# The first layer norm folded into the projections' weights and results, and the last convolution pass's results left in the features' tile

**Profile.** One profiled execution on the slowest core, in us unless ns is written; L12 is line 12 of the kernel. 1 busy time (PEld: TensorE's weight loads), 2 busy tenths in 40 slices (PEclk: granted clock), 3 DMA queues, 4 the chain that ended last, 5 costly groups with the idle time before them and its releaser, 6 DMA issues. The chain is left out here.

```text
span 1763.6 us, 43023 instructions
## 1 busy us (share of the span) xinstructions
PE 1541.0 (87%) x13365; PEld 1239.7 (70%) x13366; DVE 938.8 (53%) x2944; ACT 825.6 (47%) x1586; POOL 775.9 (44%) x1190
## 2 busy tenths in 40 slices
PE   8679998999276579999999879999999972999999
PEld 5468998999265447787788745555655542999998
DVE  4781434234278824455555647777777772333333
ACT  7675533643175333333333145766766641444443
POOL 0351432333254467766666322565555565212111
PEclk9558999999665589999999989999999995999999
DMA  6331164246696421111111030111111112333332
GB/s 169 110 100 41 49 176 140 91 118 177 191 260 184 140 74 53 51 46 47 46 47 43 1 121 20 48 40 36 44 41 41 36 48 75 99 103 101 102 101 93
DMA packets 156333, 154.40 MB, mean 88 GB/s; under 512 B 35258, under 2 KB 141356, under 8 KB 155688
## 3 DMA queue, kind: packets, MB, share of 16 engines
q1 hardware_dynamic: 139304, 119.32, 23.0%
q0 software_dynamic: 16896, 33.33, 6.7%
HBM read 99.63 MB, written 52.93 MB: 87 GB/s over the span
## 5 line engine op out<-in xcount | busy, mean ns | idle before, releaser
L943 POOL DMA_INDIRECT xs_f<-xn_dram,rows x240 | 228.5, 952 | 112.9 <-issue 68.2
L1869 ACT ACTIVATE hid_i<-p_ui,b1e 128x256 f32<-128x256 f32 x280 | 117.6, 471 | 178.3 <-PE p_ui L1822 176.7
L1607 DVE TENSOR_TENSOR probs_g<-p_sc,decay 126x1008 f32<-126x1008 f32 x128 | 153.7, 1200 | 62.6 <-PE p_sc L1374 61.3
L1563 POOL DMA_INDIRECT xs_dram<-xs,idx x128 | 129.1, 1009 | 84.3 <-DVE idx L1675 44.7
L503 PE MATMUL p_c<-x_buf,toep 126*126 126x128 f32 x768 | 149.2, 276 | 8.2 <-ACT toep L522 5.6
L1068 ACT ACTIVATE hid<-p,b 128x512 f32<-128x512 f32 x128 | 88.0, 687 | 126.3 <-PE p L999 125.2
L504 PE MATMUL p_c<-x_buf,toep 126*126 126x128 f32 x768 | 147.1, 273 | 0.0
L1833 PE MATMUL p_yi<-w,hid_i 128*128 x1120 | 138.8, 277 | 1.4 <-issue 0.8
L1822 PE MATMUL p_ui<-xt_i,w1e 128*128 128x256 f32 x560 | 134.1, 383 | 1.3 <-issue 1.3
L1833 PEld LDWEIGHTS p_yi<-w,hid_i 128*128 128x128 f32 x1120 | 130.4, 192 | 5.4 <-issue 4.1
L1010 PEld LDWEIGHTS p<-w,hid 128*64 128x64 f32 x2048 | 111.1, 137 | 23.6 <-ACT hid L1068 17.4
(11 more groups left out here) (236 smaller groups left out, 3183.8 us busy)
## 6 DMA issues: line engine op xcount, KB each, us to landing
toep<-filt_dram SPq DMA_DIRECT2D x192, 158.0 KB, 3.2
xs_i<-xs_dram SPq DMA_DIRECT2D x70, 128.0 KB, 2.0
h_i<-h_dram SPq DMA_DIRECT2D x70, 128.0 KB, 2.0
out<-res SPq DMA_DIRECT2D x70, 128.0 KB, 1.7
h_dram<-ht SPq DMA_DIRECT2D x32, 252.0 KB
att_dram<-x_buf POOLq DMA_DIRECT2D x16, 504.0 KB, 8.5
h<-h_dram SPq DMA_DIRECT2D x16, 504.0 KB
att<-att_dram SPq DMA_DIRECT2D x64, 126.0 KB
```

The source lines that it names most:

```text
L943: pool.indirect_dma_start(xs[:, c % 2, b, :], None, xn_dram[:, :], bass.IndirectOffsetOnAxis(ap=rows[:, p, b * EP + c:b * EP + c + 1], axi ...
L1563: pool.indirect_dma_start(xs_dram[:, :], bass.IndirectOffsetOnAxis(ap=idx[:, w, j:j + 1], axis=0), xs[:, w, j * F:(j + 1) * F], None).then ...
L1607: dve.tensor_tensor(probs[:, n % 2, :, :].rearrange("t (r p) x -> t r (p x)", p=2), p_s[0:HALF, :, 0:2 * HALF], decay[:, :, :].rearrange(" ...
L1869: m = act.activation(hid[:, u, c, :], p_u[u][c // 2][:, c % 2 * RB:(c % 2 + 1) * RB], ACT.Relu, bias=b1e[:, u, c:c + 1])
```

**Starting point.**

| what | value |
|---|---|
| median of 3 runs | 1769.48 us (1765.82 to 1770.78) |
| the profiled execution's own time | 1765.4 us |
| its span in the profile | 1763.6 us |
| PE busy | 1541.0 us (87%) |
| DVE busy | 938.8 us (53%) |
| ACT busy | 825.6 us (47%) |
| POOL busy | 775.9 us (44%) |
| moved by DMA | 154.40 MB, mean 88 GB/s |
| PE busy, 60 to 95 us (in `first_norm`) | 25.56 of 35 us, granted clock 0.50 |
| PE busy, 180 to 200 us (projections) | 20.00 of 20 us, granted clock 1.00 |
| PE busy, 460 to 480 us (after the last step) | 0.00 of 20 us |

**Reference program.**

```
h  = batchnorm(relu(windows(x) @ W.T + b)) * gamma + beta     # the features
n  = (h - mean(h)) / sqrt(var(h) + eps)                       # first layer norm, per token
p  = n @ W_proj                # 4 projections (s = 0..3) of 128 channels
y  = p[0]
y  = causal_conv(y, f[i]) * p[i + 1]        for i = 0, 1, 2    # along the tokens, per channel
h  = h + y
h  = h + experts0(layernorm(h))             # softmax router, top 63 tokens per expert
h  = h + retention(layernorm(h))
h  = h + experts1(layernorm(h))             # argmax router, output sorted by route
```

**Modification.**

- `first_norm` keeps only the statistics. The batch norm is written in place into `fm`; ACT issues it two quads ahead of the copies. There is no normalising, no transposing back and no copying back. The mean is taken out by multiplying all projection weights with `center` (identity less 1/128), once, on PE; the reciprocal deviations stay in `scale`, with a second copy reversed by the matrix `turn`. POOL forms them for four quads at a time.
- In `convolutions` the banks are moved to `x_buf` by DVE, as a product with `scale`. The reversed tiles that DVE made are made by ACT. `rev` lies in the third Toeplitz buffer, so that the load of the third step waits for the pass's projections. The loops over the two passes are written out.
- The results of the first pass are stored as before, in one piece; those of the second are written by DVE into the first 126 partitions of `fm`, which is also `h` of the later stages. There they are added in place. The first four quads' other operands are loaded at the end of `convolutions` into parts of `h` that are not yet used; the other loads are two per pair of quads, before they were five.

```diff
 def first_norm(nc, k, d, ident, bn, fm, w_proj, w_next, scale, h0_dram):
...
-            staggered(pe, U, ((0, to_tokens), (3, to_features)))
+            for n in range(NQ):
                 pe.wait_ge(hn_ready, n + 1)
                 pe.wait_ge(ht_copied, n + 1)
                 for j in range(QT):
+                    at = n * QN + j * HALF
+                    m = pe.transpose(p_h[n % U][0:HALF, j * F:(j + 1) * F], fm[:, at:at + HALF], ident[:, :])
                 m.then_inc(h_done, 1)
+            pe.wait_ge(w_in, 48)
+            pe.matmul(p_w[:, :], center[:, :], w_raw[:, :], start=True, stop=True).then_inc(w_centered, 1)
+            pe.wait_ge(rstd_done, NQ // U)
+            pe.matmul(p_t[0:HALF, 0:NT], turn[:, :], scale[:, 0, :], start=True, stop=True).then_inc(turned, 1)
...
-            staggered(act, U, ((1, copy_tokens), (0, batch_norm), (4, copy_features)))
+            for n in range(NQ + 2):
+                if n < NQ:
+                    batch_norm(n)
+                if n > 1:
+                    copy_tokens(n - 2)
...
-            staggered(dve, U, ((1, token_stats), (2, normed)))
+            dve.wait_ge(turned, 1)
+            dve.tensor_copy(scale[:, 1, :], p_t[0:HALF, 0:NT]).then_inc(dve_step, 1)

 def convolutions(nc, k, d, h0_dram, fm, w_proj, w_next, scale, filt_dram, att_dram):
...
-        rev = k.sb(ctx, "rev", [F, QT, HALF])
+        rev = toep[:, TR - 1, :, :].rearrange("f c t -> f (c t)")[:, 0:QN].rearrange("f (j t) -> f j t", j=QT)
...
+                    if m == TR - 1:
+                        sp.wait_ge(proj_done, (g + 1) * BANKS)
...
-                    act.activation(dst, src, ACT.Copy).then_inc(proj_copied, 1)
...
+            rows = fm[0:HALF, :].rearrange("t (r f) -> t r f", f=F)
+            sp.wait_ge(att_stored, PASSES)
+            sp.dma_start(rows[:, NT - 8 * QT:, 0:WIDE], h0_dram[:, 0:4 * QF].rearrange("t (r c) -> t r c", c=WIDE)).then_inc(rows_in, 16)
+            for o in range(2):
+                sp.dma_start(rows[:, o:4 * QT:2, 0:WIDE], att_dram[:, o, 0:8 * WIDE].rearrange("t (b c) -> t b c", c=WIDE)).then_inc(rows_in, 16)
+            sp.wait_ge(rows_in, 48)
...
-            pool.wait_ge(prod_done, PASSES * STEPS + 4)
-            store(PASSES - 1, STORES - 1)
-            for v in range(STORES):
-                pool.wait_ge(att_out[v], 16 * CHUNKS * PASSES)
...
+            for g in range(PASSES):
+                for n, (o, q) in enumerate(banks()):
+                    if n == 0:
+                        dve.wait_ge(prod_done, g * STEPS + 4)
+                    if n == BANKS // 2:
+                        dve.wait_ge(att_stored, g + 1)
+                    dve.wait_ge(proj_done, g * BANKS + n + 1)
+                    dst = x[:, o, :, :, :].rearrange("t h p (c b) -> t h (p c) b", b=B)[:, :, :, 2 * q:2 * q + 2]
+                    src = p_p[n % 4][0:HALF, :].rearrange("t (b h k) -> t h k b", b=2, h=2)
+                    by = scale[:, 1 - o, q * QT:(q + 1) * QT].rearrange("t (b h) -> t h b", h=2)
+                    by = by.unsqueeze(2).to_broadcast([HALF, 2, 2 * WIDE, 2])
+                    dve.tensor_tensor(dst, src, by, ALU.mult).then_inc(proj_copied, 1)
...
+                            if g < PASSES - 1:
+                                dst = x[:, 0, half, 0, :].rearrange("t (b c) -> t c b", b=B)[:, c0:c0 + QC, :]
+                            else:
+                                c0 = g * WIDE + q * QC
+                                dst = fm[0:HALF, :].rearrange("t (b o f) -> t o f b", o=2, f=F)[:, half, c0:c0 + QC, :]

 def attach_and_choose(...):
...
-                for g in range(NG):
-                    sp.dma_start(att[:, v, g, :, :], att_dram[g, :, :, m * 4 * CG:(m + 1) * 4 * CG]).then_inc(pair_in[v], 16)
+                sp.dma_start(att[:, v, :, :], att_dram[:, :, m * 4 * WIDE:(m + 1) * 4 * WIDE]).then_inc(pair_in[v], 16)
...
+                if n < U:
+                    lent = h[:, NT * F - 8 * QF:].rearrange("t (r f) -> t r f", f=F)[:, n * 2 * QT:(n + 1) * 2 * QT, 0:WIDE]
+                    both = h[:, n * QF:(n + 1) * QF].rearrange("t (r c) -> t r c", c=WIDE)
+                    m = dve.tensor_tensor(both, both, lent, ALU.add)
```

More of the change, by code:

```diff
@@ L259, in _, with first_norm @@
             ch.link(dve.tensor_tensor(bn[:, 1:2], small[:, 1:2], rs[:, 2:3], ALU.subtract))
-def first_norm(nc, k, d, ident, bn, fm, w_proj, h0_dram):
+def first_norm(nc, k, d, ident, bn, fm, w_proj, w_next, scale, h0_dram):
     ctx = ExitStack()
@@ L267, in first_norm @@
         U = 4
-        hn = k.sb(ctx, "hn", [F, U, QN])
+        w_raw = k.sb(ctx, "w_raw", [F, PASSES * 4 * WIDE])
+        center = k.sb(ctx, "center", [F, F])
+        turn = k.sb(ctx, "turn", [HALF, HALF])
         ht = k.sb(ctx, "ht", [HALF, U, QF])
-        xn = k.sb(ctx, "xn", [HALF, U, QF])
         lst = k.sb(ctx, "lst", [HALF, U, QT, 6])
[L272 to L275, removed]
+        lmv = k.sb(ctx, "lmv", [HALF, NT, 2])
+        lve = k.sb(ctx, "lve", [HALF, U * QT])
+        nhalf = k.sb(ctx, "nhalf_b", [HALF, U * QT])
         p_h = [k.ps(ctx, f"p_h{u}") for u in range(U)]
-        p_x = [k.ps(ctx, f"p_x{u}") for u in range(U)]
+        p_w = k.ps(ctx, "p_w")
+        p_t = k.ps(ctx, "p_t")
         hn_ready = k.sem("hn_ready")
         w_in = k.sem("w_in_b")
+        w_centered = k.sem("w_centered")
+        w_copied = k.sem("w_copied")
         h_done = k.sem("h_done")
@@ L285, in first_norm @@
         rstd_done = k.sem("rstd_done_b")
+        turned = k.sem("turned")
         pool_step = k.sem("pool_step_b")
         dve_step = k.sem("dve_step_b")
-        xn_ready = k.sem("xn_ready")
-        xt_done = k.sem("xt_done")
-        fm_copied = k.sem("fm_copied")
         block = ctx.enter_context(nc.Block())
@@ L294, in _ @@
         def _(sp):
-            sp.dma_start(w_proj[:, :, :], d["w_proj"][:, 0, :, :]).then_inc(w_in, 16)
+            for name, to in (("w_proj", w_raw), ("center", center), ("turn", turn)):
+                sp.dma_start(to[:, :], d[name]).then_inc(w_in, 16)
             with sp.Fori(0, NQ // U) as i:
@@ L301, in _ @@
                 sp.wait_ge(h0_out[u], 16 * (NQ // U + 1))
-            sp.wait_ge(w_in, 16)
+            sp.wait_ge(w_in, 48)
         @block.tensor
         def _(pe):
-            def to_tokens(n, u, i):
+            for n in range(NQ):
                 pe.wait_ge(hn_ready, n + 1)
@@ L309, in to_tokens @@
                 for j in range(QT):
-                    m = pe.transpose(p_h[u][0:HALF, j * F:(j + 1) * F], hn[:, u, j * HALF:(j + 1) * HALF], ident[:, :])
+                    at = n * QN + j * HALF
+                    m = pe.transpose(p_h[n % U][0:HALF, j * F:(j + 1) * F], fm[:, at:at + HALF], ident[:, :])
                 m.then_inc(h_done, 1)
[L313 to L319, removed]
-            staggered(pe, U, ((0, to_tokens), (3, to_features)))
+            pe.wait_ge(w_in, 48)
+            pe.matmul(p_w[:, :], center[:, :], w_raw[:, :], start=True, stop=True).then_inc(w_centered, 1)
+            pe.wait_ge(rstd_done, NQ // U)
+            pe.matmul(p_t[0:HALF, 0:NT], turn[:, :], scale[:, 0, :], start=True, stop=True).then_inc(turned, 1)
         @block.scalar
@@ L327, in _, with batch_norm, copy_tokens @@
                 act.sem_inc(h0_out[u], 16)
[L329 to L333, removed]
+            def batch_norm(n):
+                part = fm[:, n * QN:(n + 1) * QN]
+                act.activation(part, part, ACT.Identity, bias=bn[:, 1:2], scale=bn[:, 0:1]).then_inc(hn_ready, 1)
+            def copy_tokens(n):
+                u = n % U
                 act.wait_ge(h_done, n + 1)
-                act.wait_ge(h0_out[u], i * 16 + 16)
+                act.wait_ge(h0_out[u], n // U * 16 + 16)
+                since(act, var_done, n + 1 - U)
                 act.activation(ht[:, u, :], p_h[u][0:HALF, :], ACT.Copy).then_inc(ht_copied, 1)
[L338 to L341, removed]
-            staggered(act, U, ((1, copy_tokens), (0, batch_norm), (4, copy_features)))
+            for n in range(NQ + 2):
[3 more added lines that the diff above has]
+                    copy_tokens(n - 2)
+            act.wait_ge(w_centered, 1)
+            act.activation(w_proj[:, :, :].rearrange("f o k -> f (o k)"), p_w[:, 0:4 * WIDE], ACT.Copy).then_inc(w_copied, 1)
+            act.activation(w_next[:, :], p_w[:, 4 * WIDE:8 * WIDE], ACT.Copy).then_inc(w_copied, 1)
         @block.gpsimd
@@ L348, in _ @@
             ch.link(pool.memset(nhalf[:, :], -0.5))
[L349 to L355, removed]
+            for i in range(NQ // U):
+                pool.wait_ge(var_done, (i + 1) * U)
+                at = slice(i * U * QT, (i + 1) * U * QT)
+                since(pool, rstd_done, i)
+                ch.link(pool.tensor_scalar(lve[:, :], lmv[:, at, 1], EPS, None, ALU.add))
+                pool.tensor_tensor(out=scale[:, 0, at], in0=lve[:, :], in1=nhalf[:, :], op=ALU.pow).then_inc(rstd_done, 1)
         @block.vector
         def _(dve):
```

(112 more changed lines are left out.)

**Forecast.** The prediction took a ring of ACT and PE to bound the first norm, PE the projections, and store, barrier and loads the first sum; 30 - 6 + 4.6 + 12 + 5 = 46 us saved gave 1723 us, range 1706 to 1743 us.

**After the run.** The edit saved 3.9% of the run time.

The changed kernel takes 1699.97 us (median of 4 runs, 1694.61 to 1703.31) against 1769.68 us of the kernel before (4 runs beside it): the ratio is 0.9607, with a 95% interval of 0.9577 to 0.9637. The predicted 1723 us and the whole range, 1706 to 1743 us, lie above it. The profiled execution's span is 1696.8 us against 1763.6 us, 66.8 us less; these are two single executions, so their difference is not quite that of the medians (69.7 us).

What follows compares the result with a forecast made beforehand.

Steps and rivals of the forecast that it cites:

- the two largest terms: First norm, 30 us saved; idle time of DVE between the last step and the first sum, 12 us saved.
- the two small terms: Projections, 6 us charged and 4.6 us won; the sums' waits for transfers, about 5 us saved.
- the ring: First norm: ACT's batch norm, PE's transposes, ACT's copy, then the next batch norm bound a quad at 2.49 us.
- The step that failed: First norm: ACT's own 0.80 us batch norm and 0.60 us copy remain, 1.4 us, estimated 1.5 us a quad.
- the fixed part of the stage: First norm: the tail (deviations, reversing matmul) replaces one of like length, so 30 of 32 us saved are kept.
- DVE's statistics would stand close behind ACT: First norm: DVE's statistics were to follow close behind ACT's own work of 1.4 us a quad.
- The second step that was mis-sized: Between last step and first sum: the store goes, early rows still land before the barrier; 12 us of 25.07 us saved.
- 6 us charged for the reversed tiles: Projections, both passes: ACT probably no faster than DVE at reversed tiles, third Toeplitz load held back; 6 us lost.
- 4.6 us won at the pass's start: Projections: the written-out loop removes the 4.6 us of issue at the pass's start.
- The 5 us to be saved of the sums' waits: Later sums: half the result bytes and fewer issues save about 5 of 7 us; DVE's search soon binds.
- The way to a slower kernel: Projections: DVE's product takes 1.4 us a bank against PE's 0.9; 128 banks lose 64 us, near 1788 us; slower 0.05.

**Why the gain was larger than predicted.**

The kernel became 69.7 us faster (1769.68 to 1699.97 us, ratio 0.9607, interval 0.9577 to 0.9637), and 46 us were predicted. The direction and the two largest terms, in their order, were right, but both were too small; of the two small terms one was more than twice too large and one had the wrong sign. The four missed the spans' difference by 12.3 us (first norm), 7.7 us (before the first sum), 5.3 us (projections and steps) and -2.8 us (the sums). The first alone would have left the time inside the stated range (1723 less 12 is 1711 us); it took the others as well to carry it below 1706 us.

**The main cause: the first norm, 42.3 of the 66.8 us of span.** Two limits stood close together in it, and the change takes both away. The first was a ring through ACT and PE: batch norm, PE's four transposes (1.11 us), ACT's copy, and only then the next batch norm, 2.49 us a quad. The second was DVE, which with statistics and normalising was busy for 87% of that time. The four combinations, from the first batch norm to the first projection:

| | normalising kept | normalising folded away |
|---|---|---|
| copy before the next batch norm | 88.1 us | 86.5 us |
| ACT two quads ahead | 79.3 us | 45.8 us |

The folding alone saves 1.6 us of the stage, because the ring still turns at 2.5 us (the changed kernel without the look-ahead took 1740.24 us). The look-ahead alone saves 8.8 us, because DVE then works without a gap at 2.27 us a quad (the kernel before with the look-ahead alone took 1760.68 us, ratio 0.9947, interval 0.9933 to 0.9961). Together they save 42.3 us: four times the sum of the two alone. The prediction named the ring, rightly, as what bounded the stage, and did not say that opening it alone would run into DVE. As it reckoned with both parts at once, that did not enter its sum.

**The step that failed: that with the ring open ACT's own work, 0.80 us of batch norm and 0.60 us of copy, is 1.4 us a quad, estimated at 1.5 us.** ACT did become the limit (busy for 37.99 of 38.55 us), but a quad takes 1.18 us. Recorded durations of neighbouring instructions on ACT overlap: the batch norm starts 0.48 us after the start of a copy recorded at 0.62 us, and the copy 0.70 us after a batch norm recorded at 0.84 us. The trace of the kernel before showed this already: a copy that started at 130.81 us is recorded with 0.60 us, and the batch norm behind it starts at 131.30 us, 0.49 us later; the next instruction on ACT starts another 0.70 us later, though the batch norm is recorded with 0.80 us:

```profile
131.30 0.80 ACT L330 ACTIVATE hn<-fm,bn 128x504 f32 x1
...
132.00 0.58 ACT L341 ACTIVATE fm<-p_x 128x504 f32 x1
```

What to add up was the distance between starts, 0.49 + 0.70 us = 1.19 us. The Trainium skill's page "ScalarE: Activation LUTs", section "What ACT_TABLE_LOAD costs", says that ACTIVATEs back to back overlap by about 93 ns; the trace of the kernel before agrees with 0.11 us (0.60 us recorded, 0.49 us between starts), while in the changed kernel the records overlap by 0.14 us (0.62 us recorded, 0.48 us between starts). 32 quads times the missing 0.32 us are 10 us, and another 2 us were rounded away; the fixed part of the stage was judged rightly (88.1 less 32 times 2.49 leaves 8.4 us, 45.8 less 32 times 1.18 leaves 8.0 us).

That DVE's statistics would stand close behind ACT was right, and closer than it sounds. When ACT has done its last copy, DVE still takes 1.17 us a quad without an idle time (96.64 less 95.47), while ACT's copies came 1.18 us apart from the first on (58.56 and 59.74 us in the timeline of the changed kernel). So to relieve ACT alone would hardly shorten the stage further; this is read from the trace and was not tried:

```profile
94.08 0.60 ACT L336 ACTIVATE ht<-p_h 126x512 f32<-126x512 f32 x1 [0.23 <-issue]
...
95.47 0.38 DVE L368 BATCH_NORM_AGGREGATE lmv<-lst 126x2 f32<-126x6 f32 x4
...
96.64 0.38 DVE L368 BATCH_NORM_AGGREGATE lmv<-lst 126x2 f32<-126x6 f32 x4
```

**The second step that was mis-sized: 12 us saved before the first sum, as the store goes and the early rows still have to land before the barrier. It was 19.7 us.** Of the 25.07 us that DVE idled between the last product and the first sum, the store was worth 14.7 us (putting one of the same size back into the changed kernel brought the idle time to 20.15 us and the kernel to 1714.71 us) and the loads 6.1 us (issuing them behind the barrier made it 11.50 us). The early rows do have to land before the barrier and cost about 4 us there (5.42 us less the 1.05 us that the barrier took with the loads behind it). What was wrong was a remainder of some 13 us (25.07 less 12), where only 5.4 us were left.

**The projections, with 6 us charged for the reversed tiles and 4.6 us won at the pass's start, had the wrong sign in sum: 3.9 us were won, from the first projection to the last product.** The reversed tiles on ACT take 308 ns, where DVE took 228 ns, and the banks that use them cost PE 64.5 us in place of 62.3 us: 2.2 us, not 6. With the loop over the passes written out, the issue of 4.65 us is gone, and more. In the kernel before, PE stood still for 4.65 us at the start of pass 2, and its granted clock was 0.59 over the next 6.1 us, most of them at the lower level of 1.2 GHz. These are its timeline and its view by windows:

```profile
300.39 11.81 PE L483 MATMUL p_p<-w_proj,fm 128*126 128x128 f32 x83 [4.65 <-issue]
```

```profile
300.40:306.50 6.10, 6.10 (x33) 6.10 (x34) 0.00 (x0) 1.84 (x3) 0.06 (x1) 0.59 0.01 3
306.50:320.00 13.50, 13.50 (x125) 13.50 (x125) 0.36 (x2) 9.42 (x16) 6.29 (x8) 1.00 0.87 261
```

In the changed kernel PE goes from the last step of pass 1 straight into the projections, and the clock stays at 1.00:

```profile
256.05 0.38 PE L506 MATMUL p_c<-x_buf,toep 126*126 126x128 f32 x2
...
256.27 11.93 PE L485 MATMUL p_p<-fm 128*126 128x128 f32 x107
```

```profile
256.20:259.00 2.80, 2.80 (x28) 2.80 (x27) 2.42 (x4) 0.00 (x0) 0.00 (x0) 1.00 0.01 3
```

The unreversed banks cost PE 59.0 us in place of 61.7 us, 2.7 us less. Holding the third Toeplitz load back cost little: PE's idle time before the steps' first matmuls is 8.7 us against 8.2 us. These pieces come to 4.65 + 2.7 - 2.2 - 0.5 = 4.6 us, close to the 3.9 us that the two traces differ by. That the written-out loop is the cause was not tried apart from the rest; it is read from the two traces.

**The 5 us to be saved of the sums' waits were too much: it was 2.2 us.** DVE's waits for transfers in the later sums fell from about 7 to 3.6 us, by 3.4 us, and the stretch from the first sum to the first gather of the experts' rows by 2.2 us. DVE is busy there for 99.69 of 120.57 us with sums, statistics and search, which the prediction had named as what would bind.

**The way to a slower kernel, a scaled product on DVE at twice 691 ns, did not come.** The scaled product, in pairs of elements and with a broadcast factor, takes 692 ns, no more than the plain product of the same size (691 ns), and hides under PE, whose banks come 0.88 us apart (113.65 less 112.77 us in the timeline of the changed kernel).

**What to carry to other kernels.**

Add up distances between starts, not recorded durations, when an engine is to become the limit: a timeline of the kernel before with two neighbouring rows gives the distance. Where an engine that hardly any wait is put down to is busy for 87% of a stage, as DVE was here,, the chain that ends the waits and that engine are two limits, and a change that removes one of them is worth little (1.6 and 8.8 us here, 42.3 us together) until the other goes as well; try both halves alone before judging either. A store at the end of a stage is paid for with its landing at the barrier (14.7 us here), and keeping its data on chip is worth that landing.

**What was unexpected of the hardware.**

- ACT's recorded durations grow while its pace does not. In the changed kernel's first norm the batch norm is recorded with 0.83 us at 69.62 us and with 0.91 us at 91.96 us, and the copy with 0.61 and 0.69 us; the batch norms start 1.17 to 1.18 us apart throughout.

```profile
69.62 0.83 ACT L329 ACTIVATE fm<-fm,bn 128x504 f32<-128x504 f32 x1
...
70.32 0.61 ACT L336 ACTIVATE ht<-p_h 126x512 f32<-126x512 f32 x1
...
70.80 0.83 ACT L329 ACTIVATE fm<-fm,bn 128x504 f32<-128x504 f32 x1
...
90.78 0.91 ACT L329 ACTIVATE fm<-fm,bn 128x504 f32<-128x504 f32 x1
...
91.48 0.69 ACT L336 ACTIVATE ht<-p_h 126x512 f32<-126x512 f32 x1
...
91.96 0.91 ACT L329 ACTIVATE fm<-fm,bn 128x504 f32<-128x504 f32 x1
```

- PE's granted clock in the first norm was 0.50 (1.2 GHz) before and with the look-ahead undone; 0.71 with the look-ahead alone and 0.81 in the changed kernel are means of stretches at either level. Where the ring is closed, the clock is part of the pace: the four transposes stand in the ring with 1.11 us. In the changed kernel the same four took 0.66 us at a granted clock of 1.00, so at that clock the ring would be shorter by some 0.45 us of its 2.49 us a quad (an estimate from the two durations; no run shows it). In the changed kernel itself the clock did not set the pace: ACT's copies came 1.17 to 1.18 us apart at 1.00 and at 0.51. The transposes, and the changed kernel's view by windows in two neighbouring stretches:

```profile
88.20 0.66 PE L314 MATMUL p_h<-ident_e,fm 128*126 128x128 f32 x4 [0.52 <-ACT fm L329]
```

```profile
63.40:69.30 5.90, 3.28 (x20) 2.10 (x20) 5.73 (x41) 5.90 (x11) 3.63 (x4) 1.00 0.69 217
69.30:76.00 6.70, 6.24 (x24) 4.17 (x24) 6.49 (x47) 6.70 (x12) 5.18 (x3) 0.51 0.70 220
```

- A barrier of all engines took 1.05 us from the last product's end to the first row behind it, where no load had to land before it (the changed kernel with the early loads behind the barrier).
